# Four products per distance tile: seeding the norms into PSUM from ScalarE, and a wider early part of the last sweep

## The diff under test

For three of the four pairs of a tile, the product with `pick` is gone. ScalarE instead writes the halved, negated norms from SBUF into the PSUM pair (`seed`), and the three products of `z` accumulate on them. The seed of pair n+2 is issued right behind the move of pair n, since both use the same banks. The fourth pair (chunks 6 and 7) keeps its product. VectorE no longer makes the low part of the norms for the three pairs. The early part of the last sweep takes three chunks of 512 columns in place of two, so five chunks remain after the distance stage; its weights are now scaled in place in `h1`.

```diff
@@ -33,7 +33,8 @@
 K = CHUNK // P
 SLOTS = 4
 NEAR = 4
-EARLY = 2
+EARLY = 3
+PICKED = 3
 SECOND_ORDER = (0, 7, 1, 6, 2, 5, 3, 4)
 FINISH_STEP = 4
 UPPER_AHEAD = (0, 0, 0, 0, 1, 2, 2, 3)
@@ -162,8 +163,8 @@
         z_norm = region("z_norm", 64, [P, N], F32R)
 
         rows = region("rows", 0, [P, 2, N])
-        feat_c = region("feat_c", 80, [P, TILES, P])
-        early_tiles = region("early_tiles", 96, [P, TILE_SLOTS, EARLY, CHUNK])
+        z_half = region("z_half", 64, [P, N])
+        early_tiles = region("early_tiles", 88, [P, TILE_SLOTS, EARLY, CHUNK])
 
         gathered = [region(f"gathered{s}", o, [P, K * NEAR, P]) for s, o in enumerate((32, 40, 72))]
         y_all = region("y_all", 48, [P, N])
...
@@ -288,6 +291,14 @@
         pairs = [(0, 0), (0, 3), (0, 1), (0, 2)] + [(t, q) for t in range(1, TILES) for q in range(PAIRS)]
         pair_no = {tq: n for n, tq in enumerate(pairs)}
 
+
+        seeds = [0] + [n + 2 for n in range(len(pairs) - 2) if pairs[n + 2][1] != PICKED]
+        seed_no = {n: m for m, n in enumerate(seeds)}
+
+        def pair_banks(n):
+            bank = BANK_PAIRS + 2 * (n % 2)
+            return psum[:, bank:bank + 2, :].rearrange("p b n -> p (b n)")
+
         block = ctx.enter_context(nc.Block())
 
 
@@ -380,6 +391,8 @@
             def weights(n, rhs):
 
                 pe.wait_ge(w_used, n + 1)
+                if n == 2 * CHUNKS:
+                    pe.wait_ge(y_kept, EARLY)
                 for k in range(K):
                     last = nc.tensor.matmul(ps_w[:, k, :], prod_t[:, k * P:(k + 1) * P], rhs[:, :], start=True, stop=True)
                 return last
@@ -454,13 +467,19 @@
             def pair(t, q):
 
                 at = pair_no[t, q]
-                pe.wait_ge(pair_free, at + 1)
                 rows_at = slice(t * P, (t + 1) * P)
-                parts = ((pick[:, :], z_norm), (z_hi[:, rows_at], z_hi), (z_hi[:, rows_at], z_lo), (z_lo[:, rows_at], z_hi))
+                parts = [(z_hi[:, rows_at], z_hi), (z_hi[:, rows_at], z_lo), (z_lo[:, rows_at], z_hi)]
+                if q == PICKED:
+                    parts = [(pick[:, :], z_norm)] + parts
+                    if at >= 2:
+                        pe.wait_ge(pair_free, at - 1)
+                else:
+                    pe.wait_ge(seeded, seed_no[at] + 1)
                 for m, (lhs, rhs) in enumerate(parts):
                     for b in range(2):
                         last = nc.tensor.matmul(psum[:, BANK_PAIRS + 2 * (at % 2) + b, :], lhs, cols(rhs, 2 * q + b),
-                                                start=(m == 0), stop=(m == len(parts) - 1))
+                                                start=(m == 0 and q == PICKED), stop=(m == len(parts) - 1),
+                                                skip_group_check=(q != PICKED))
                 last.then_inc(pair_ready, 1)
 
             def early(k, weights_at):
@@ -470,6 +489,8 @@
                                             start=False, stop=False, skip_group_check=True)
                 last.then_inc(tile_used, 1)
 
+            nc.tensor.matmul(psum[:, BANK_PAIRS, :], zeros[:, 0:P], zeros[:, :], start=True, stop=False,
+                             skip_group_check=True).then_inc(banks_open, 1)
             turn_z(CHUNKS - 2)
             weigh2(CHUNKS - 1)
             sum_squares(CHUNKS - 2)
@@ -494,7 +515,7 @@
                 if i >= 2:
                     pe.wait_ge(tile_in[k], (i - 1) * DMA)
                     pe.wait_ge(feat_c_ready, i - 1)
-                    early(k, feat_c[:, t - 2 * K, :])
+                    early(k, h1[:, t - 2 * K, :])
 
             def turn_near(c):
 
@@ -513,9 +534,9 @@
                 pe.wait_ge(feat_c_ready, i + 1)
                 for k in range(K):
                     pe.wait_ge(tile_in[k], (i + 1) * DMA)
-                    early(k, feat_c[:, i * K + k, :])
-
-            pe.wait_ge(pair_free, TILES * PAIRS + 2)
+                    early(k, h1[:, i * K + k, :])
+
+            pe.wait_ge(pair_free, TILES * PAIRS)
             done = 0
             for i, (c, g) in enumerate(THIRD):
                 if c == EARLY:
@@ -524,7 +545,7 @@
                     pe.wait_ge(feat_c_ready, g + 1)
                 if g == 0 and c >= EARLY + STREAM_BANKS:
                     pe.wait_ge(y_kept, c - STREAM_BANKS + 1)
-                plain(THIRD_AT + i, feat_c, BANK_STREAM + (c - EARLY) % STREAM_BANKS, g == 0, g == GROUPS - 1)
+                plain(THIRD_AT + i, h1, BANK_STREAM + (c - EARLY) % STREAM_BANKS, g == 0, g == GROUPS - 1)
                 done += 1
                 m, past = divmod(done - TURN_FIRST, TURN_STEP)
                 if m >= 0 and past == 0:
@@ -637,7 +658,11 @@
             def upper_norm(k):
 
                 act.wait_ge(q_psum, k + 2)
-                nc.scalar.activation(cols(z_norm, SECOND_ORDER[k]), psum[:, q_bank(k), :], ACT.Copy, scale=-0.5).then_inc(q_split, 1)
+                c = SECOND_ORDER[k]
+                if c // 2 == PICKED:
+                    nc.scalar.activation(cols(z_norm, c), psum[:, q_bank(k), :], ACT.Copy, scale=-0.5).then_inc(q_split, 1)
+                else:
+                    nc.scalar.activation(cols(z_half, c), psum[:, q_bank(k), :], ACT.Copy, scale=-0.5).then_inc(q_done, 1)
 
             for n in range(SECOND_AT, THIRD_AT):
                 upper(n)
@@ -658,23 +683,35 @@
 
                 at = pair_no[t, q]
                 act.wait_ge(pair_ready, at + 1)
-                nc.scalar.activation(rows[:, t % 2, q * 2 * CHUNK:(q + 1) * 2 * CHUNK],
-                                     psum[:, BANK_PAIRS + 2 * (at % 2):BANK_PAIRS + 2 * (at % 2) + 2, :].rearrange("p b n -> p (b n)"),
+                nc.scalar.activation(rows[:, t % 2, q * 2 * CHUNK:(q + 1) * 2 * CHUNK], pair_banks(at),
                                      ACT.Identity, scale=2.0, bias=neg_sq[:, t:t + 1]).then_inc(pair_free, 1)
 
-
-            act.sem_inc(pair_free, 2)
+            def seed(n):
+
+                if n in seed_no:
+                    if n >= 2:
+                        wait_apart(act, pair_free, n - 1)
+                    q = pairs[n][1]
+                    nc.scalar.activation(pair_banks(n), z_half[:, q * 2 * CHUNK:(q + 1) * 2 * CHUNK], ACT.Copy).then_inc(seeded, 1)
+
             upper_norm(CHUNKS - 3)
+            act.wait_ge(banks_open, 1)
+            wait_apart(act, q_done, CHUNKS - 1)
+            seed(0)
             squares(CHUNKS - 2)
             upper_z(CHUNKS - 2)
             upper_norm(CHUNKS - 2)
             upper_z(CHUNKS - 1)
             row_pair(0, 0)
+            seed(2)
             upper_norm(CHUNKS - 1)
             row_pair(0, 3)
+            seed(3)
+            squares(CHUNKS - 1)
             row_pair(0, 1)
-            squares(CHUNKS - 1)
+            seed(4)
             row_pair(0, 2)
+            seed(5)
 
             def similarities(i):
 
@@ -687,6 +724,7 @@
                     act.wait_ge(row_free, t - 1)
                 for q in range(PAIRS):
                     row_pair(t, q)
+                    seed(pair_no[t, q] + 2)
                 if k == 1 and i >= 1:
                     similarities(i - 1)
             similarities(GROUPS - 1)
@@ -930,7 +968,7 @@
 
             def lower_norm(k):
 
-                dve.wait_ge(q_split, k + 1)
+                dve.wait_ge(q_split, sum(c // 2 == PICKED for c in SECOND_ORDER[:k + 1]))
                 low = cols(z_norm, SECOND_ORDER[k])[P // 2:P]
                 nc.vector.scalar_tensor_tensor(out=low, in0=psum[P // 2:P, q_bank(k), :], scalar=-0.5, in1=low.bitcast(F32),
                                                op0=ALU.mult, op1=ALU.subtract).then_inc(q_done, 1)
@@ -954,26 +992,23 @@
                 for k in range(CHUNKS):
                     if n == finish_at[k] + 7:
                         lower_z(k)
-                    if n == finish_at[k] + 9:
+                    if n == finish_at[k] + 9 and SECOND_ORDER[k] // 2 == PICKED:
                         lower_norm(k)
                     if n == finish_at[k] + 3:
                         leaky(k)
                     if n == finish_at[k] + 1:
                         product2(k)
-            lower_norm(CHUNKS - 3)
             product2(CHUNKS - 1)
             leaky(CHUNKS - 1)
             lower_z(CHUNKS - 2)
-            lower_norm(CHUNKS - 2)
             lower_z(CHUNKS - 1)
-            lower_norm(CHUNKS - 1)
 
 
             def search(i, before):
                 dve.drain()
                 for k in range(K):
                     t = i * K + k
-                    wait_apart(dve, pair_free, (t + 1) * PAIRS + 2)
+                    wait_apart(dve, pair_free, (t + 1) * PAIRS)
                     nc.vector.max(top8[:, k, :], rows[:, t % 2, :])
                     dve.drain()
                     nc.vector.max_index(idx8[:, k, :], top8[:, k, :], rows[:, t % 2, :]).then_inc(row_free, 1)
@@ -1075,10 +1110,10 @@
                 pool.wait_ge(deg2_wanted, i + 1)
```

(6 more changed lines are left out.)

## What the kernel has to compute

```python
h = jnp.maximum(_layernorm(x), 0.0)
x = x + _L0_gnn_ref(h, adj, ...)            # first sweep over adj
h = jnp.maximum(_layernorm(x), 0.0)

def _lap_mul(A, x):
    d = 1.0 / jnp.sqrt(jnp.sum(A, axis=-1))
    return d[:, None] * (A @ (d[:, None] * x))
z = leaky_relu(_lap_mul(A, h) @ W1 + b1, 0.1)   # second sweep
sq = jnp.sum(z * z, axis=-1)
d2 = jnp.maximum(sq[:, None] + sq[None, :] - 2.0 * (z @ z.T), 0.0)
S = jnp.exp(-jnp.sqrt(d2 + 1e-10) / 2.0)
S = jnp.where(rank_in_row(S) < 4, S, 0.0)       # the four nearest
out = _lap_mul(S + A, h) @ W2 + b2              # last sweep
x = x + out
```

## Where the time went without the edit

| what | value |
|---|---|
| time, median of 3 (lowest to highest) | 943.02 us (942.17 to 944.39) |
| the profiled execution's own time | 942.59 us |
| its span in the profile | 940.8 us |
| TensorE busy, matmul | 892.4 us (95%) |
| VectorE busy | 716.8 us (76%) |
| ScalarE busy | 387.9 us (41%) |
| GpSimd busy | 219.5 us (23%) |
| distance stage, first MAX8 to last | 454.5 to 739.3 us |
| gathers, first issue to last | 759.4 to 926.9 us |
| from 600 to 640 us, busy | TensorE 39.90, VectorE 38.89, ScalarE 19.62 us |
| from 850 to 900 us | TensorE 50.00 us busy, DMA share 0.96 |

### Its profile

How to read it: one execution, slowest core, us unless ns; L and a number is a source line. 1 busy time by engine, 2 the same in 40 slices (tenths; PEclk the granted TensorE clock), 3 DMA queues, 4 the chain that set the end, 5 groups by cost and what they waited for, 6 DMA issues and landing times.

```text
span 940.8 us, 8959 instructions
## 1 busy us (share of the span) xinstructions
PE 892.4 (95%) x3266; PEld 591.7 (63%) x3266; DVE 716.8 (76%) x672; ACT 387.9 (41%) x567; POOL 219.5 (23%) x210
## 2 busy tenths in 40 slices
PE   6999999999999879998989999999999999999994
PEld 2545665777777657776767677777777544444442
DVE  6799999999989959997699999999999801111212
ACT  4322133242443557775644545454544103222222
POOL 2100000020110000000010311311302267777773
PEclk9999999999999999999999999999999999999997
DMA  9876656554636777888000222323232679999982
GB/s 331 312 280 236 267 216 253 219 185 179 224 140 220 307 272 270 310 316 286 24 1 0 56 66 58 73 63 66 57 68 56 192 260 354 335 334 370 347 314 61
DMA packets 44396, 187.70 MB, mean 200 GB/s; under 512 B 5568, under 2 KB 14656, under 8 KB 25408
## 3 DMA queue, kind: packets, MB, share of 16 engines
q1 hardware_dynamic: 34240, 174.08, 52.9%
q0 software_dynamic: 4736, 10.49, 3.6%
q10 hardware_dynamic: 5376, 2.56, 0.9%
HBM read 182.91 MB, written 4.19 MB: 199 GB/s over the span
## 4 chain that ended last, share of the span: by engine, by line
DVE 32%; DVEq 22%; POOL 15%; PE 12%; issue 12%; ACT 5%; DMA 1%; ACTq 0%; POOLq 0%
POOL gathered L1104 13%; DVEq L978 12%; DVE acc L772 8%; DVE top L977 7%; DVE idx L979 7%; PE psum L346 4%; DVEq L982 4%; DVE a_lo L778 4%; DVEq L765 3%; ACT a_hi L590 3%; PE psum L367 2%; PE psum L358 2%; PE psum L360 2%; PE psum L384 1%; POOL pow_out L1054 1%
## 5 line engine op out<-in xcount | busy, mean ns | idle before, releaser
L661 ACT ACTIVATE rows<-psum,neg_sq 128x1024 f32<-128x1024 f32 x128 | 142.2, 1117 | 146.5 <-PE psum L462 79.4
L590 ACT ACTIVATE a_hi<-ring 128x2048 fp32r<-128x2048 f32 x64 | 122.1, 1913 | 131.6 <-PE psum L367 72.5
L346 PE MATMUL psum<-ring,feat_c 128*128 128x512 f32 x384 | 167.3, 592 | 0.0
L778 DVE TENSOR_TENSOR a_lo<-ring,a_hi 128x2048 fp32r<-128x2048 f32 x64 | 146.0, 2286 | 11.6 <-ACT a_hi L590 11.3
L977 DVE MAX8 top<-rows 128x8 f32<-128x4096 f32 x32 | 141.3, 4417 | 7.7 <-ACT rows L661 6.3
L979 DVE FIND_INDEX8 idx<-top,rows 128x8 uint32<-128x4096 f32 x32 | 141.4, 4419 | 0.0
L772 DVE TENSOR_TENSOR acc<-acc,ring 128x2048 f32<-128x2048 f32 x56 | 131.2, 2343 | 5.2
L1104 POOL DMA_INDIRECT gathered<-scaled_features,idx_now x128 | 123.9, 968 | 43.9 <-issue 37.6
L346 PE MATMUL psum<-ring,feat_a 128*128 128x512 f32 x288 | 129.0, 600 | 0.0
L346 PEld LDWEIGHTS psum<-ring,feat_c 128*128 128x128 f32 x384 | 72.0, 190 | 86.1 <-issue 85.8
L358 PE MATMUL psum<-a_hi,feat_b_hi 128*128 128x512 f32 x256 | 104.4, 408 | 4.5 <-ACT a_hi L590 2.3
(11 more groups left out here) (110 smaller groups left out, 966.2 us busy)
## 6 DMA issues: line engine op xcount, KB each, us to landing
ring<-in_at SPq DMA_DIRECT2D x148, 1024.0 KB, 5.0
early_tiles<-in_at SPq DMA_DIRECT2D x32, 512.0 KB, 5.0
x_sb<-in_x SPq DMA_DIRECT2D x8, 256.0 KB, 8.3
scaled_features<-feat_c POOLq DMA_DIRECT2D x8, 256.0 KB, 2.8
gathered<-scaled_features,idx_now POOLq DMA_INDIRECT x128, 5.3
out<-out_sb ACTq DMA_DIRECT2D x8, 256.0 KB, 4.7
b_row<-in_b ACTq DMA_DIRECT2D x3, 64.0 KB, 9.7
w<-in_w ACTq DMA_DIRECT2D x2, 64.0 KB, 10.0
```

The lines of the kernel that those rows point to most:

```text
L346: last = nc.tensor.matmul(psum[:, bank, :], feat[:, s * K + k, :], slot(n)[:, k, :], start=(first and k == 0), stop=(final and k == K - 1))
L590: nc.scalar.activation(a_parts2[0][:, m % 2], slot(n), ACT.Copy).then_inc(hi_ready, 1)
L661: nc.scalar.activation(rows[:, t % 2, q * 2 * CHUNK:(q + 1) * 2 * CHUNK], psum[:, BANK_PAIRS + 2 * (at % 2):BANK_PAIRS + 2 * (at % 2) + 2, ...
L778: return nc.vector.tensor_tensor(a_parts2[1][:, m % 2], slot(n), a_parts2[0][:, m % 2].bitcast(F32), ALU.subtract)
```

## Forecast, written ahead of the run

A 9.8 us loop through TensorE and ScalarE was to bound the distance stage, 0.6 us over VectorE's 9.19 on 24 tiles: 14 us, 2 hidden, plus 1, about 12, less latency credit 10 us slower; 953 us, range 943 to 958.

## Timing with the edit

New time over old: 1.0155, so slower.

The changed kernel takes 958.34 us (median of 4, 956.76 to 958.88); the kernel before took 942.60 us beside it. The ratio is 1.0155, with a 95% interval from 1.0129 to 1.0180: about 15 us slower. The profiled execution took 956.76 us, with a span of 955.0 us against 940.8 us.

A forecast was written before the change was run, and what follows sets the result against it.

The forecast's parts named there:

- The cause of the slowdown: Distance stage: a loop through TensorE's and ScalarE's order, closed by the seed, takes 9.8 us a tile against VectorE's 9.19.
- That VectorE set the pace before: Distance stage before the change: VectorE's MAX8 sets the pace, 32 starts from 454.5 to 739.3 us, 9.19 us a tile.
- That TensorE's tile gets cheaper in the sum and dearer in the loop: TensorE in the distance stage: sum falls from about 9.1 to 8.6 us a tile, but the seed's loop takes 9.8 us.
- The size of the loop and of the sum: Distance stage: loop 9.8 us, 0.6 over 9.19 on 24 tiles, 14 us; sum about 12, less credit 10 us slower.
- credit for shorter latencies: Whole sum: shorter latencies were to take the slowdown from about 12 us to 10 us.
- The lead of the rows over VectorE: Distance stage: the second row buffer was to hide about 2 us of the loop's excess, once.
- the 1 us at the stage's start: Distance stage's start: seeds ahead of the first complete row, against a shorter VectorE chain, add 1 us.
- That two or three seeds delay the first row: Start of the distance stage: two or three seeds enter ScalarE's sequence before the first complete row; net plus 1 us.
- That the end belongs to the gathers: Behind the distance stage: GpSimd's gathers and issue gaps fill 85% of the chain, so eight fewer TensorE blocks shorten nothing.

## Afterwards

### Why the prediction was right on the cause and short on the size

The forecast was 953 us, 10 us slower, with a range of 943 to 958. Measured were 958.34 us beside 942.60 for the kernel before, 15.7 us slower: a third of a microsecond above the range's upper end.

**The cause of the slowdown.** In the distance stage each tile now waits for a loop through two engines' fixed orders, as forecast: the first pair's products, ScalarE's move, the seed of the third pair, the third and fourth pair, the early part of the last sweep, and back to the next first pair. It takes 9.90 us, where VectorE's search needs 9.19. VectorE waits for rows 20 times, 13.2 us in all, and the stage is 13.6 us longer. Of the change's two parts it is the third chunk that makes the loop too long: with the seeding alone the kernel took 943.87 us. The proof that the loop and not the amount of work sets the pace is a change of order alone. With the early part put between the first and second pair, the same work ran at 9.37 us a tile, and the kernel took 946.89 us, not 958.34. Between the second and third pair it ran at 10.17 us and took 966.68 us.

**That VectorE set the pace before.** Right: in the chain of waits from 560 to 735 us it stood alone, and with the seeding alone, in which ScalarE has the same 3 us more a tile, the stage took 285.1 us against 284.8 and the kernel 943.87 us against 942.37.

**That TensorE's tile gets cheaper in the sum and dearer in the loop.** Right. By sums TensorE's tile was to fall from 9.1 to 8.6 us. With the third chunk and no seeding the tile took 10.0 us, all of it TensorE's (that kernel took 960.57 us), and with both it took 9.90 us: three products of 0.46 us were replaced by a wait of about the same length, so the seeding bought 0.1 us a tile. The product with `pick` needed only a free bank; a seeded pair needs the bank freed and then 1.03 us more of ScalarE, inside the loop. Of the order of work the Trainium skill, "PSUM — Partial Sum Buffer", section "Engine vs sequencer instructions", says that ScalarE's queue is strictly first in, first out and that matmuls start and end in program order. The trace agrees: at each place that the early part was given, the pair behind it started only when its 2.6 us were over.

**The size of the loop and of the sum.** This step was mis-sized. The loop was counted as 9.8 us and the sum was then given credit for shorter latencies, 2 us over the kernel. The loop took 9.90 us; the latencies were no shorter than counted. The seed was 1.03 us, not the 1.12 assumed, but the first step of a seeded pair took 0.56 us, not 0.46 (619.40 to 619.96 us), and ScalarE's move started 0.26 us behind the pair, not 0.20. Over 24 tiles 0.1 us is 2.4 us, and the withdrawn credit 2 more. The terms were also added up wrongly: 14 for the loop, less 2, plus 1 is 13 us, not 12. Two terms erred the other way. The lead of the rows over VectorE was to hide 2 us; 24 tiles at 0.71 us are 17.0 us and the stage grew by 13.6, so it hid 3.4. And the 1 us at the stage's start did not show: the first MAX8 starts at 454.5 us in both profiles.

**That two or three seeds delay the first row.** The changed kernel's first MAX8 starts at 454.5 us, as before. With the seeding alone it starts at 456.2 us and the kernel is 1.5 us slower. The profiles of the other three kernels have it from 453.8 us (without any seed) to 456.4, so the traces don't settle this term; in all of them it is under 2 us.

**That the end belongs to the gathers.** Right. TensorE's last block starts at 919.1 us, 22 us ahead of the last gather at 941.1, where it was 3.7 us ahead before (923.2 and 926.9). The first gather to the last took 165.9 us after the change and 167.5 before. In the chain of waits from 744 us to the end, the gathers and their issue gaps still hold 79%:

```profile
by line: POOL gathered L1139 57.1%; issue 21.8%; PE psum L480 2.3%; DMA scaled_features<-h 2.3%; DVE top L1012 2.1%; DVEq L1017 2.1%; POOL dist L1106 1.4%; DMA gathered<-scaled_features,idx_now 1.2%; ACT rows L686 1.1%; PE psum L397 1.0%; P
```

The eight blocks taken out of this part brought no gain that shows: with the early part between the first and second pair, the distance stage was 1.5 us longer than before (454.9 to 741.2), and the kernel took 946.89 us, 4 us more than the 942.91 of the kernel before beside it.

**What was not foreseen.** From the last MAX8 to the first gather it took 20.1 us before and 22.3 after, and 23.6 with the early part between the first and second pair. The first gather waits for the last store of the scaled features (256 KB). In the kernel before, four ring loads of 1 MB each are issued from 740.7 to 751.3 us and the store follows at 755.5; after the change they are issued from 757.7 to 768.3 and the store follows at 769.1. Here are the ring loads (start us, us to issue them all) before and after the change, and then the busy times and the DMA share (the figure before the last) while the store is under way, again before and after:

```profile
740.70 10.63 SPq L305 DMA_DIRECT2D ring<-in_at  x4
```

```profile
757.67 10.63 SPq L316 DMA_DIRECT2D ring<-in_at  x4
```

```profile
755.50:758.30 2.80, 2.80 (x8) 1.33 (x7) 0.00 (x0) 0.00 (x0) 0.81 (x1) 1.00 0.33 100
```

```profile
769.10:774.10 5.00, 5.00 (x13) 2.25 (x12) 0.00 (x0) 0.00 (x0) 0.82 (x2) 1.00 0.71 274
```

The store took 2.8 us at a DMA share of 0.33 and 4.9 us at 0.71. The other kernels fall into the same two groups: 2.8 us with the seeding alone, where the last ring load was issued 3.6 us ahead of the store, and 6.2 to 7.0 us in the three others with three early chunks, where it was issued 0.8 to 1.0 us ahead. That the loads slow the store is argued from these rows; no run separated the two.

### What to carry to other kernels

When work moves from one engine to another that takes turns with it on the same buffer, don't compare sums of busy time only. Walk from one instruction to its own next occurrence, through each wait and through everything that stands ahead in an in-order queue, and take the longest such loop; do it for every loop before moving anything, as moving a block out of one loop can put it into a longer one. Put independent work where the longest loop comes out shortest: the same 2.6 us block gave 9.37, 9.90 or 10.17 us a tile by its place alone. And before moving work out of a later stage, see what ends that stage; here it was 128 indirect gathers, which don't shrink with TensorE's blocks.

### What the runs showed of the hardware that was not expected

- A stage can be slow with no engine full. After the change VectorE was busy for 36.76, TensorE for 35.80 (its weight loads for 24.08) and ScalarE for 30.07 of 40 us. The Trainium skill, "Perfetto Trace Analysis", section "Identifying the Most-Contended Engine", advises to take the engine with the highest occupancy as the bottleneck. Here that would be VectorE, whose searches were not in the chain from 560 to 740 us at all; the measurement decides, and the pace was the loop's.
- ScalarE writes 128 x 1024 values from SBUF into PSUM in 1.03 us, and moves as many from PSUM to SBUF in 1.09 to 1.12 us. Between its own move and the seed that waits for it lie 0.12 us.
- An early matmul of 128 x 512 takes 0.86 us (2.58 us for the three, which the trace lists as six rows) against 0.23 us for one of the split products. The Trainium skill, "FP8 and Floating Point Precision", section "TensorE Precision Notes", says that true FP32 takes four passes; the trace agrees, with 3.7 times the time.
